# New turn tables for the five engines of an eight-layer network in two interleaved streams

**Profile.** The page is one execution under the profiler, slowest core; times in us unless marked ns, Lnnn a source line. Parts: engine busy times, 40 slices in busy tenths (PEclk is TensorE's granted clock), DMA queues, the critical chain, the costliest instruction groups (busy, mean ns, idle before and its releaser), DMA issues.

```text
span 1421.3 us, 14697 instructions
## 1 busy us (share of the span) xinstructions
PE 1098.7 (77%) x4840; PEld 693.3 (49%) x4840; DVE 889.6 (63%) x1891; ACT 621.5 (44%) x1161; POOL 280.2 (20%) x257
## 2 busy tenths in 40 slices
PE   0988666767768686774986699979989799897991
PEld 0544522223335333441666575445546465686881
DVE  4588579997885688989772255652733751453442
ACT  1543376334543564534873353244262533732330
POOL 1200112333112011317214503100000014014404
PEclk9999866888988678966997899998999989899996
DMA  9000000000000000001555762000000004549882
GB/s 363 17 0 1 1 0 1 0 0 0 0 0 0 1 0 1 0 1 61 156 179 162 214 210 68 9 1 0 1 1 0 1 4 161 181 138 303 275 302 70
DMA packets 46465, 102.51 MB, mean 72 GB/s; under 512 B 4648, under 2 KB 30384, under 8 KB 45744
## 3 DMA queue, kind: packets, MB, share of 16 engines
q1 hardware_dynamic: 41712, 88.25, 19.0%
q0 software_dynamic: 4096, 8.40, 1.9%
q10 hardware_dynamic: 576, 4.87, 0.8%
HBM read 87.21 MB, written 14.29 MB: 71 GB/s over the span
## 4 chain that ended last, share of the span: by engine, by line
PE 41%; DVE 13%; ACT 8%; issue 7%; DMA 7%; POOL 6%; SPq 1%; POOLq 0%; DVEq 0%; ACTq 0%
PE ps L1688 6%; PE ps L1854 5%; DMA expert_ring<-in_e_dram 5%; PE ps L1792 4%; PE ps L1523 3%; PE ps L1824 3%; PE ps L1575 3%; POOL slots_dram L664 2%; DVE up L1279 2%; PE ps L1764 2%; DVE big L1286 2%; PE ps L1812 2%; PE ps L1892 1%; PE ps L1705 1%; PE ps L1866 1%
## 5 line engine op out<-in xcount | busy, mean ns | idle before, releaser
L1792 PE MATMUL ps<-big,expert_ring 128*128 128x128 f32 x1104 | 152.2, 289 | 40.0 <-DMA expert_ring<-in_e_dram 29.3
L1279 DVE TENSOR_TENSOR_SCAN up<-cv,big 128x512 f32<-128x512 f32 x128 | 161.8, 1303 | 15.0 <-ACT cv L852 12.7
L608 POOL TENSOR_TENSOR rstd<-ve,nhalf 128x4 f32<-128x4 f32 (+1 forms) x40 | 45.0, 1125 | 632.8 <-DVE ve L1060 487.5
L1792 PEld LDWEIGHTS ps<-big,expert_ring 128*128 128x128 f32 x1104 | 139.8, 201 | 52.6 <-DMA expert_ring<-in_e_dram 36.8
L1688 PE MATMUL ps<-big,consts 128*128 128x512 f32 x256 | 156.6, 746 | 0.0
L645 POOL TENSOR_TENSOR big<-big,mt 128x512 f32<-128x512 f32 x64 | 87.8, 1372 | 310.6 <-ACT mt L845 189.1
L1705 PE MATMUL ps<-q,row_pick 96*128 96x512 bf16 x128 | 55.6, 452 | 89.9 <-DVE big L1286 67.9
L1854 PE MATMUL ps<-big,weights 128*128 128x512 f32 x256 | 120.6, 617 | 5.2 <-DVE big L1448 5.2
L1764 PE MATMUL ps<-expert_ring,big 128*128 128x128 f32 x736 | 103.0, 285 | 3.6 <-DVE big L1396 1.3
L1764 PEld LDWEIGHTS ps<-expert_ring,big 128*128 128x128 f32 x736 | 94.4, 200 | 8.1 <-ACT big L898 4.0
L1396 DVE SCALAR_TENSOR_TENSOR big<-ps,expert_ring,key 128x128 f32<-128x128 f32 x184 | 51.9, 344 | 73.8 <-PE ps L1792 62.7
(11 more groups left out here) (247 smaller groups left out, 1939.5 us busy)
## 6 DMA issues: line engine op xcount, KB each, us to landing
expert_ring<-in_e_dram SPq DMA_DIRECT2D x46, 836.0 KB, 4.8
expert_ring<-in_e_dram SPq DMA_DIRECT2D x46, 578.0 KB, 4.2
big<-slots_dram SPq DMA_DIRECT2D x20, 256.0 KB, 4.6
results_dram<-mt SPq DMA_DIRECT2D x20, 256.0 KB, 5.3
weights<-in_w_dram ACTq DMA_DIRECT2D x1, 3072.0 KB, 18.4
slots_dram<-big SPq DMA_DIRECT2D x2, 1024.0 KB, 17.8
weights<-in_w_dram SPq DMA_DIRECT2D x1, 1600.0 KB, 12.2
big<-in_sel_dram SPq DMA_DIRECT2D x1, 1024.0 KB, 6.3
```

The source lines that it names most:

```text
L1279: dve.tensor_tensor_scan(UP[s][:, j, PAD:PAD + T], CV[s][:, j, :], BIG2[s][:, j, :], 0.0, ALU.mult, ALU.add).then_inc(m_scan[s], 1)
L1792: last = pe.matmul(bank4(s, r if m else b % 2)[:, k, :], ring[:, q % RING, r * T + k * P:r * T + (k + 1) * P], XGT[s][:, b // 4 % 4, b % 4 ...
```

**Starting point.**

| | before |
|---|---|
| time, median of 3 runs | 1423.33 us (1422.32 to 1423.52) |
| the profiled execution's own time | 1424.03 us |
| its span | 1421.3 us |
| mean granted TensorE clock | 0.878 |
| TensorE (PE) matmul busy | 1098.7 us (77%) |
| VectorE (DVE) busy | 889.6 us (63%) |
| ScalarE (ACT) busy | 621.5 us (44%) |
| GpSimd (POOL) busy | 280.2 us (20%) |
| chain that ended last, by engine | PE 41%, DVE 13%, ACT 8%, issue 7%, DMA 7%, POOL 6% |

**Reference program.**

```python
x = L0_attn_x                                   # (4, 512, 128) float32
x = x + _L0_attn_ref(_layernorm(x), ...)        # conv, silu, scan over 64 states, gate, layernorm, projection
x = x + _L0_ffn_ref(_layernorm(x), ...)         # sigmoid(xr Wr) * (relu(xk Wk)^2 Wv)
x = x + _L1_attn_ref(_layernorm(x), ...)        # Mamba block, 16 states
x = x + _L1_ffn_ref(_layernorm(x), ...)         # 8 experts, top 2, GELU
x = x + _L2_attn_ref(_layernorm(x), ...)        # linear attention, 16 heads
x = x + _L2_ffn_ref(_layernorm(x), ...)         # gated ternary MLP, 512 hidden
x = x + _L3_attn_ref(_layernorm(x), ...)        # scan over 16 states, RMS norm
x = x + _L3_ffn_ref(_layernorm(x), ...)         # 8 experts, top 2, gated SiLU
```

**Modification.** Only the lists in `RUNS` change. The number of turns in each list stays, every instruction stays as it was, with its tiles and its waits; what changes is how the turns of the two streams are interleaved on each engine. The diff, cut to the beginning and the end of the PE list, the end of the DVE list, and the POOL and SP lists whole; the ACT list is changed throughout, as the PE and DVE lists are.

```diff
@@ -108,42 +108,42 @@
 
 RUNS = {
     "pe": [
...
-        1, 2, 1, 1, 1, 2, 8, 1, 4, 5, 2, 2, 1, 1, 1, 1, 2, 2, 2, 2, 1, 2, 2, 5, 4, 2, 3, 5, 40, 2, 1, 23, 1,
...
-        1, 1, 4, 1, 30, 1, 1, 8, 1, 1, 1, 5, 2, 6, 1, 8, 1, 1, 1, 2, 1, 9, 1, 1, 2, 1, 1, 3, 1, 29, 75],
+        1, 1, 1, 1, 1, 1, 8, 1, 4, 5, 2, 2, 2, 2, 2, 2, 5, 4, 2, 2, 2, 2, 1, 1, 2, 4, 1, 2, 29, 1, 10, 2, 1,
...
+        2, 2, 1, 3, 1, 30, 7, 1, 2, 1, 3, 1, 3, 1, 5, 1, 6, 1, 14, 1, 5, 1, 7, 1, 1, 2, 1, 1, 2, 1, 19, 75],
     "act": [
...
     "dve": [
...
-        1, 1, 2, 1, 7, 2, 3, 1, 2, 1, 4, 1, 2, 1, 1, 3, 3, 1, 1, 2, 1, 1, 2, 1, 1, 3, 2, 1, 1, 4, 2, 2, 1,
-        2, 1, 4, 1, 2, 4, 2, 2, 2, 1, 2, 1, 2, 1, 1, 1, 2, 1, 1, 1, 19, 7, 1, 2, 1, 4, 1, 2, 1, 35],
...
+        5, 1, 1, 1, 6, 1, 2, 2, 1, 2, 3, 1, 1, 2, 2, 1, 2, 4, 3, 3, 2, 2, 1, 2, 1, 4, 1, 2, 4, 12, 2, 2, 1,
+        2, 1, 2, 2, 2, 2, 13, 1, 1, 2, 1, 3, 1, 3, 1, 41],
     "pool": [
-        1, 2, 1, 1, 2, 1, 1, 1, 2, 2, 4, 1, 2, 1, 3, 1, 2, 1, 3, 1, 2, 2, 1, 1, 1, 8, 2, 2, 11, 1, 6, 1, 1,
-        2, 5, 1, 2, 1, 3, 1, 3, 1, 3, 1, 1, 28, 18, 17, 1, 1, 2, 1, 1, 2, 1, 1, 18, 19, 16, 16],
+        1, 1, 1, 1, 1, 1, 1, 1, 3, 2, 1, 1, 6, 1, 2, 1, 2, 1, 3, 1, 2, 2, 1, 1, 1, 9, 1, 1, 1, 1, 11, 1, 6,
+        1, 1, 2, 4, 1, 2, 1, 3, 1, 3, 1, 3, 1, 2, 28, 18, 17, 1, 1, 3, 3, 1, 1, 18, 19, 16, 16],
     "sp": [
-        1, 1, 32, 2, 3, 33, 34, 8, 1, 7, 1, 3, 1, 19],
+        1, 1, 32, 2, 3, 33, 34, 2, 1, 8, 1, 5, 1, 22],
 }
 NLAYERS = 8
```

**Effect.** Slower: a run takes 0.83% more time than it did.

The kernel with the new tables takes 1433.28 us (median of 13 runs, 1426.02 to 1437.24), the kernel before in the same comparison 1422.17 us (13 runs, 1413.94 to 1425.0). The ratio is 1.0083 with a 95% interval of 1.006 to 1.0107: 0.83%, near 12 us, slower. The profiled execution's own time is 1431.82 us, its span 1429.0 us.

A forecast was written before the change was run, and what follows sets the result against it. Neither compute engine was taken as full between 180 and 720 us; TensorE lost most time waiting for VectorE, the busier of the two. Sum: 1423.3 - 12 + 5 = 1416 us, range 1395 to 1434 us.

The forecast's parts named there:

- the handover: Stream 0's last experts to stream 1's: result store ahead of slot loads, TensorE standing about 7 instead of 2.4 us, near 5 lost.
- a new order recovers about an eighth of VectorE's idle time there: Between 180 and 720 us: pairing the streams differently fills waits and saves 11 to 12 us of VectorE's 91 us idle.
- I expect no other change at either end: Kernel's start and end: nothing further changes beyond the 5 us loss and stream 0's earlier gather, about 2 us, given back.
- every duration of the rows stays: Whole kernel: work moves only in each engine's order, so instruction durations stay and only waits can change.
- The way to slower that was named: Filled waits reappear at other joints; handover and stream 1's later scatter cost 8 us together, giving 1431 us; slower had 0.36.

The follow-up runs named there:

- the last section alone: Kernel before with only the turns from about 1200 us (last experts of both streams, end of stream 1's last scan) new: 1422.47 us, ratio 1.0032.

**Why the prediction was wrong.**

**The main cause.** The new tables are 0.83% slower because of their first section, the turns of layers 0 and 1 up to about 190 us. With only this section new the kernel takes 1.0108 of the time before (1.0083 to 1.0134), and with only this section old 1.0027 (1.0009 to 1.0045). In it stream 1 is held back behind stream 0, in two steps. The turns up to about 105 us delay its convolutions: put alone into the old tables they make TensorE wait 2.57 and 3.43 us for them ahead of its second scan, end stream 0's first feed-forward 6.9 us late, and cost 0.42% (0.21 to 0.63). The turns of 105 to 150 us then put that scan, 8.85 us of matmuls that covered stream 0's 8 us of statistics and normalisation, behind the transposes that wait for that normalisation, and TensorE stands 6.71 and 5.65 us.

That exchange is dear by itself: put alone into the old tables it costs 1.27% (0.74 to 1.81). But in the new tables it is not shown to make the difference. Put back there alone, it brings back nothing (1.0086, 1.0053 to 1.0119), and stream 0 is still 7.7 us late instead of 8.3, while TensorE then waits 2.58 and 3.43 us for stream 1's convolutions instead of 6.71 us for the normalisation. Near 743 us the new tables are 8.4 us late; with the 4.5 us of the handover that gives an estimate of 13 us, where 11.8 are measured (0.83% of 1422.17).

**The step that failed: "a new order recovers about an eighth of VectorE's idle time there, that is 11 to 12 us".** It was placed between 180 and 720 us, since TensorE lost most there (154 us without matmuls, VectorE 91 us idle). There is no such gain. In the kernel whose first section alone is old, and in which the new turns of this stretch begin with no delay, 579.0 us pass from the end of stream 0's first feed-forward to the end of the last Mamba layer, and 564.1 from the end of stream 1's; before it was 578.8 and 563.7. In the new tables TensorE's wait for the scan products grew from 67.9 to 86.8 us. The idle time had been read as a reserve, and of the 55.5 us for normalised rows 21.12 stand before the first transposes of the first layer at 35.53 us, in the opening of the kernel, and only 20.4 in the stretch meant. An eighth was a share with no turn behind it. I had not said which instruction would fill which wait, only that waits were there to be filled. All that was new outside the first section, taken together, is 0.27% slower (0.09 to 0.45), about 4 us, which is near what the handover alone costs. So nothing is left of the 12 us.

**The step that was left out: "I expect no other change at either end".** The lists were read at their ends, and not at their beginnings, where the delay of stream 1 could have been seen before any run: TensorE's list has `2, 3, 5, 40, 2` before and `4, 1, 2, 29, 1, 10, 2` in the new tables. Five turns of stream 1 stood in front of forty of stream 0; now the first of the forty stands in front of them, and stream 1's second scan behind the last. Stream 0's forty begin with transposes that need a normalisation. Ahead of this, stream 1's projections and convolutions had already been put later. No term of the sum stood for any of it, and the delay that it makes, 8.3 us of stream 0 and 22.4 us of stream 1, is there before 205 us.

**The handover: the order and the size were right, the working only in part.** It was forecast that the last result store would go ahead of stream 1's slot loads, and that TensorE would stand about 7 us instead of 2.4. It stands 7.56 us, and with only the last section new 6.74 us. The price was forecast near 5 us; the last section alone costs 0.32% (0.04 to 0.61), 4.5 us. But the 7 us were taken from the loads, which had needed 7.1 us from issue to the transposes, and they needed 2.9 here. The rest is that they were issued 4.3 us behind the store (1316.02 against 1311.75), since SP's queue waited 3.9 us for the scatter of stream 1. With only the last section new it waited 3.3 us. The prediction had named this scatter only for the slower case. That two errors gave the right size is luck.

**A smaller step: "every duration of the rows stays".** The matmuls, the same 4840 in both profiles, took 1081.1 us instead of 1098.7, while the mean granted clock was 0.888 instead of 0.878. From 450 to 745 us the clock was 0.86 instead of 0.82. So durations moved too, if to the side of less time.

The measured 1433.28 us lies just inside the range given, 1395 to 1434 us, but on the side that was held the less likely (0.36 against 0.52 for faster).

**The way to slower that was named** gave 1431 us: the filled waits turn up at other joints, since a late step of one stream holds the other, and the end of the kernel costs 8 us. That a late step of one stream holds the other is what the runs show, and the late scatter is there too. But all 8 us stood at the end, where 4.5 are measured, and nothing for the first 190 us, where most of the loss is. That 1431 lies near 1433.28 is in part luck.

**What stays open.** The parts of the first section don't add up (1.97% alone, 1.08% together), so the share of each in the new tables is not settled. That the turns up to 105 us carry most of the delay is read from the traces; they were not put back alone. The granted clock is a second unknown: 0.873 to 0.880 in the six executions with only the first section new, against 0.878 to 0.892 for the kernel before, and no run keeps it the same. No engine's list was exchanged by itself.

**What to carry to other kernels.**

Where two streams share in-order engines, look first for each long chain on another engine (statistics, power, normalisation) and ask which block of the other stream covers it on TensorE, and whether it is ready by then. A block put behind the waiting instruction covers nothing. Waiting time in a profile is no reserve that a reordering draws on by itself; book a gain only for a named instruction that moves into a named wait. And read a changed order from its first turns, for both streams. A delay of one stream alone was taken up here: with only the turns of 145 to 190 us new, stream 1 was 13.1 us late at 193 us and 1.8 us late at 444 us. A delay of both was not: with only the turns of 105 to 150 us new they were 21.6 and 22.4 us late, and near 743 us it was still 22.7.

**What the runs showed of the hardware that was not expected.**

The granted clock went with the order of the turns. From 450 to 745 us it was 0.86 or 0.87 in the four traces that have the new order there, 0.81 or 0.82 in five of the six with the old order, and 0.85 in the sixth. The stretch was no shorter for it.

Single executions scattered more than I had counted on: in the kernels traced here VectorE's first statistics begin between 29.76 and 33.07 us, after the same loads, and the kernel before ranged over 1409.59 to 1424.06 us in 23 runs. A difference of a few microseconds between two single traces is therefore read from one instruction to another within a trace and not from the span, and even so the same order came out 3.1 us late once and 0.9 us early later in the same trace.
